# Projection and first attention unit: constants requested later, last stores ahead of operand loads on two queues, more fill products

**Profiler page.** How to read it: one execution, slowest core, us unless ns; L and a number is a source line. 1 busy time by engine, 2 the same in 40 slices (tenths; PEclk the granted TensorE clock), 3 DMA queues, 4 the chain that set the end, 5 groups by cost and what they waited for, 6 DMA issues and landing times. The chain is left out here.

```text
span 720.4 us, 13085 instructions; the slowest of 8 cores (712.1 to 720.4 us)
## 1 busy us (share of the span) xinstructions
PE 647.3 (90%) x4964; PEld 380.6 (53%) x4964; DVE 542.9 (75%) x735; ACT 433.9 (60%) x815; POOL 170.2 (24%) x328
## 2 busy tenths in 40 slices
PE   1789798899999999999999999879899799897987
PEld 1677343434434444344444444233588788686957
DVE  4795499988999989999998999291076787766632
ACT  2554148377788877888878888849536151633141
POOL 1450134211202222013121031270632322202020
PEclk9889799999999999999999999979899999998989
DMA  6959811192000840007400000660110000000000
GB/s 192 292 183 202 205 42 59 21 200 48 3 17 3 135 91 4 17 2 123 102 4 19 1 18 32 172 186 25 55 56 24 1 0 1 1 1 0 1 30 29
DMA packets 26214, 46.76 MB, mean 65 GB/s; under 512 B 7272, under 2 KB 13544, under 8 KB 24488
## 3 DMA queue, kind: packets, MB, share of 16 engines
q1 hardware_dynamic: 25288, 42.99, 24.6%
q10 hardware_dynamic: 864, 2.95, 1.3%
HBM read 29.54 MB, written 15.86 MB: 63 GB/s over the span
## 5 line engine op out<-in xcount | busy, mean ns | idle before, releaser
L989 ACT ACTIVATE prob<-p_score 128x512 f32<-128x512 f32 x510 | 277.1, 611 | 74.0 <-PE p_score L1013 65.5
L854 DVE TENSOR_REDUCE part_max<-p_peak 128x2 f32<-128x1024 f32 x224 | 267.5, 1216 | 27.3 <-PE p_peak L1047 25.0
L1047 PE MATMUL p_peak<-k_op,q_op 48*128 48x512 f32 (+3 forms) x640 | 195.6, 424 | 0.0
L1013 PE MATMUL p_score<-q_op,k_op 50*128 50x512 f32 (+3 forms) x601 | 189.4, 408 | 3.6 <-DVE part_max L854 1.5
L1075 PE MATMUL p_out<-prob,v_op 128*32 128x256 f32 (+3 forms) x2008 | 166.7, 410 | 0.9 <-ACT o_t L995 0.4
L1013 PEld LDWEIGHTS p_score<-q_op,k_op 50*128 50x128 f32 x601 | 87.6, 186 | 97.0 <-DVE part_max L854 49.9
L796 POOL TENSOR_SCALAR_AFFINE_SELECT prob<-prob 128x256 f32<-128x256 f32 (+1 forms) x112 | 52.0, 481 | 193.0 <-ACT prob L989 193.0
L1047 PEld LDWEIGHTS p_peak<-k_op,q_op 48*128 48x128 f32 x640 | 88.0, 187 | 14.2 <-issue 13.8
L1075 PEld LDWEIGHTS p_out<-prob,v_op 128*32 128x32 f32 x2008 | 41.3, 108 | 75.2 <-issue 39.3
L1758 PE MATMUL d_h<-x_t,up_half 128*128 128x512 f32 x288 | 74.4, 418 | 4.8 <-PEq L612 2.7
L1771 PE MATMUL d_y<-down_half,d_hidden 128*128 128x256 f32 x576 | 75.3, 292 | 3.6 <-DVE d_hidden L1497 3.6
(11 more groups left out here) (169 smaller groups left out, 677.1 us busy)
## 6 DMA issues: line engine op xcount, KB each, us to landing
q_op<-q_parts SPq DMA_DIRECT2D x18, 256.0 KB, 8.6
k_op<-k_parts SPq DMA_DIRECT2D x18, 256.0 KB, 8.6
q_parts<-a_parts SPq DMA_DIRECT2D x8, 512.0 KB, 6.4
k_parts<-a_parts SPq DMA_DIRECT2D x8, 512.0 KB, 10.0
ctx<-o_t SPq DMA_DIRECT2D x16, 256.0 KB, 2.0
x_early<-in_x SPq DMA_DIRECT2D x4, 512.0 KB, 7.8
num<-ctx SPq DMA_DIRECT2D x16, 128.0 KB
inv_rows<-inv SPq DMA_DIRECT2D x16, 128.0 KB
```

The lines of the kernel that those rows point to most:

```text
L854: dve.tensor_reduce(part_max[:, g, 2 * p:2 * p + 2, at], tile, AX.X, ALU.max)\
L989: act.activation(prob[:, i % ST.PBUF, par, :], bank_of(u, z, s, par), ACT.Exp, scale=SCALE)\
L1013: return pe.matmul(out[:, at:at + n], k_op[z][half(par, ROWS), p, kb * P:(kb + 1) * P], q_op[z][half(par, ROWS), p, q0:q0 + n], start=True ...
L1047: return pe.matmul(bank[:, at:at + n], q_op[y][half(par, PROD), p, q0:q0 + P], k_op[y][half(par, PROD), p, key:key + n], start=start, stop ...
```

**Old kernel.**

| what | us |
|---|---|
| median of 3 runs (lowest, highest) | 732.11 (728.7, 748.08) |
| profiled execution, its own time | 723.2 |
| span of the slowest core in it (cores 712.1 to 720.4) | 720.4 |
| TensorE matmul busy / VectorE / ScalarE / GpSimd | 647.3 / 542.9 / 433.9 / 170.2 |
| one peak reduction (L854, mean of 224) | 1.216 |
| VectorE's last split of q, k parts (L441), start and length | 63.26, 2.48 |
| operand loads of block 1 on SyncE's queue, first and last issue | 64.09, 72.27 |
| operand load by block, median from issue to landing | 4.7 to 4.8 |
| granted clock in 60 to 70, 70 to 80, 80 to 90, 90 to 100 us | 1.00, 0.78, 0.71, 1.00 |

**Reference program.**

```python
# x: (4, 2048, 256); 16 heads of 16; hidden 1024
x = x + attention(layernorm(x))      # causal softmax(q k^T / 4) v, then W_o, b_o
x = x + ffn(layernorm(x))            # W_exp, 10 butterfly stages, exact gelu, 10 stages, W_con
x = x + recurrent_mix(layernorm(x))  # decayed running sum, sigmoid gate, Wv, Wr, Wo
x = x + ffn(layernorm(x))            # the same weights

def butterfly(y, weights, dim):
    for stage in range(weights.shape[0]):
        s = 2 ** stage
        nb = dim // (2 * s)
        yr = y.reshape(*lead, nb, 2, s)
        a, b = yr[..., 0, :], yr[..., 1, :]
        w = weights[stage].reshape(nb, s, 2, 2)
        y = stack([w[..., 0, 0] * a + w[..., 0, 1] * b,
                   w[..., 1, 0] * a + w[..., 1, 1] * b], -2).reshape(*lead, dim)
    return y
```

**Patch.** Fills behind the projection go from 20 to 24; ahead of a peak of the lead there are two instead of one (with a constant product, or where the peak has a mask), and three instead of two elsewhere. The constants are asked for one or two blocks later, on SyncE's and ScalarE's queues; GpSimd multiplies the paths in blocks 2 and 3 instead of 0 and 1. Of the operand loads only block 0's stay ahead of the meeting; those of blocks 1 to 3 are issued behind it, one half by SyncE, the other by ScalarE.

```diff
--- before.py
+++ after.py
@@ -25,8 +25,8 @@
 NBLK = BATCH * BPS
 POSTS = NBLK // 2
 EPS = 1e-5
-GAP_FILL = 20
-LEAD_WARM = (0,), (0, 1)
+GAP_FILL = 24
+LEAD_WARM = (0, 1), (0, 1, 0)
 WARM_UNTIL = 10
 
 
@@ -314,7 +314,7 @@
         made = sem("a_made")
         rows_loaded = sem("a_rows_loaded")
         rows_added = sem("a_rows_added")
-        paths_loaded = sem("a_paths_loaded")
+        paths_loaded = [sem(f"a_paths_loaded{i}") for i in range(2)]
         path_step = sem("a_path_step")
         block = ctx.enter_context(nc.Block())
         x_tiles = w.x.rearrange("b (n j p) c -> (b n) p j c", n=BPS, p=P)
@@ -336,12 +336,13 @@
             sp.dma_start(k.w_raw[:], w.W_qkv).then_inc(k.w_loaded, 16)
             sp.dma_start(x_in[:, 1], x_tiles[1]).then_inc(x_loaded[1], 16)
 
-            def late_inputs():
-
-                for i in range(2):
-                    sp.dma_start(k.paths[:, i], w.path_weights[:, i]).then_inc(paths_loaded, 16)
-                for dst, i in ((k.row_bias[:, 0], 0), (k.row_bias[:, 1], 1), (k.bias_rest, 2)):
-                    sp.dma_start(dst, w.rows[0, i].unsqueeze(0).broadcast_to([P, D])).then_inc(rows_loaded, 16)
+            def late_inputs(j):
+
+                if 1 <= j < 3:
+                    sp.dma_start(k.paths[:, j - 1], w.path_weights[:, j - 1]).then_inc(paths_loaded[j - 1], 16)
+                if j == 1:
+                    for dst, i in ((k.row_bias[:, 0], 0), (k.row_bias[:, 1], 1), (k.bias_rest, 2)):
+                        sp.dma_start(dst, w.rows[0, i].unsqueeze(0).broadcast_to([P, D])).then_inc(rows_loaded, 16)
 
             def store(b, j):
                 t = b * BPS + j
@@ -365,15 +366,15 @@
             def body(b, j):
                 if not (b == BATCH - 1 and j >= BPS - 2):
                     load(b, j + 2) if j + 2 < BPS else load(b + 1, j + 2 - BPS)
-                if (b, j) == (0, 0):
-                    late_inputs()
+                late_inputs(j)
                 if (b, j) != (0, 0):
                     if j:
                         store(b, j - 1)
                     else:
                         store(b - 1, BPS - 1)
-                if j >= 2:
-                    first_unit(k, sp, j - 2)
+                if j == 2:
+                    for i in range(2):
+                        first_unit(k, sp, 0, i)
             sequences(sp, body)
             store(BATCH - 1, BPS - 1)
 
@@ -399,7 +400,7 @@
                     here = k.paths[:, which, :, path_columns(m)].rearrange("p t (r j) -> p t r j", r=2)
                     before = k.paths[:, which, :, path_columns(m - 1)]
                     if m == 1:
-                        pool.wait_ge(paths_loaded, 2 * 16)
+                        pool.wait_ge(paths_loaded[which], 16)
                     else:
                         pool.wait_ge(path_step, which * (LOW - 1) + m - 1)
                     pool.tensor_tensor(here, here, before.unsqueeze(2).broadcast_to([P, HT, 2, 2 ** m]), ALU.mult)\
@@ -419,8 +420,8 @@
                     k.inverse_std_of_input(pool, *((b, j + 2) if j + 2 < BPS else (b + 1, j + 2 - BPS)))
                 if (b, j) == (0, 1):
                     masks()
-                if j < 2:
-                    low_paths(j)
+                if j >= 2:
+                    low_paths(j - 2)
                 if j == 2:
                     pool.wait_ge(rows_loaded, 3 * 16)
                     pool.tensor_tensor(k.row_bias[:, 1], k.row_bias[:, 1], k.bias_rest, ALU.add).then_inc(rows_added, 1)
@@ -520,7 +521,7 @@
                         p_v[:, :, g * GH * HD:(g + 1) * GH * HD], ACT.Copy).then_inc(v_copied, 1)
                 if j < HIGH:
                     act.wait_ge(k.small_loaded, 3 * 16)
-                    if j == 0:
+                    if j == 1:
                         late_inputs()
                     wait(act, k.high_done[1], PAIRS * j)
                     first_products(k, act, k.down_x, j, DOWN_STAGES[j])
@@ -591,12 +592,12 @@
         .then_inc(k.loaded[z] if j is None else k.first_loaded[j], 16)
 
 
-def first_unit(k, sp, j):
-
-    sp.wait_ge(k.parts_stored[j % 2], 16 * 2 * CT * (j // 2 + 1))
-    apart(sp)
-    for i in range(ST.PIECES):
-        operand_load(k, sp, 0, 0, i, j)
+def first_unit(k, eng, j, which):
+
+    eng.wait_ge(k.parts_stored[j % 2], 16 * 2 * CT * (j // 2 + 1))
+    apart(eng)
+    for i in range(which, ST.PIECES, 2):
+        operand_load(k, eng, 0, 0, i, j)
 
 
 def ones_rows(k, sp, z):
@@ -698,8 +699,8 @@
 
         @block.sync
         def _(sp):
-            for j in range(BPS - 2, BPS):
-                first_unit(k, sp, j)
+            for j in range(1, BPS):
+                first_unit(k, sp, j, 0)
             for z in range(2):
                 ones_rows(k, sp, z)
 
@@ -945,6 +946,8 @@
 
             def matrices():
 
+                for j in range(1, BPS - 1):
+                    first_unit(k, act, j, 1)
                 act.activation(k.decay[:, 0], k.channel[:, 0], ACT.Exp).then_inc(decay_step, 1)
                 act.wait_ge(decay_step, 1)
                 act.activation(k.decay[:, 1], k.decay[:, 0], ACT.Exp, scale=-1.0).then_inc(decay_step, 1)
@@ -952,6 +955,7 @@
                     act.wait_ge(applied, t + 1)
                     act.activation(k.up_x[0][:, t], free_banks[t % 4][:, 0:D + 1], ACT.Copy).then_inc(up_copied, 1)
                 act.wait_ge(up_copied, HT)
+                first_unit(k, act, BPS - 1, 1)
                 for m in range(HIGH):
                     wait(act, k.high_done[0], PAIRS * m)
                     high_products(k, act, 0, k.up_x, m, UP_STAGES[m])
```

**Outcome.** Run time went up by 0.77%.

| | before | changed |
|---|---|---|
| all executions of the series, median (lowest, highest), us | 732.34 (717.83, 749.37), 20 | 727.67 (724.22, 762.65), 20 |
| ratio, changed to before, and its 95% interval | | 1.0077 [1.0045, 1.0110] |
| profiled execution: spans of the eight cores, median (range) | 714.2 (712.1 to 720.4) | 722.1 (713.5 to 727.0) |

The change made the kernel slower by 0.8%.

The account below looks back on a forecast made before the run. Bound by the projection on TensorE and its helpers, then the all-engine meeting, then the lead's alternating TensorE products and VectorE reductions. 6 + 2 - 5.6 gains about 2.5 us; with some more clock in the lead, 728 us, from 721 to 735.

Parts of the forecast that it names:

- The fills of the lead: Lead of the attention: another fill adds 0.21 us; 4.6 us on some 22 constant-product steps, about 1 us on the others.
- The meeting: Meeting of all engines ahead of the attention: comes near 71.5 us, 5 us earlier, with the operand loads behind it.
- The first five steps: Start of the lead: TensorE not idle, clock should not fall; these steps, 10.6 us before, lose about 3 us.
- Block 1's operand loads: Behind the meeting and last store: 4 us to issue on two queues, 4.7 to land, giving back part of the gain.
- the strongest one to the other side: Lead: block 1's loads land late, TensorE idles, its clock falls, fills cost all they can: 736 us; no separate chance given.
- The projection: Projection: path products no longer slow VectorE's 6.47 us of products, TensorE's 2.27 us wait can shrink; 2 us gained.
- the first term: Meeting and first five steps of the lead, less what block 1's loads give back: 6 us gained.

**Why the prediction was wrong.**

**Main cause.** The change wins 5.4 us at the meeting of all engines ahead of the attention (first fill behind the projection to the first peak's reduction: 12.2 us before, 6.8 changed), and operand loads that are now issued only behind that meeting take it all back: from the first fill to the ninth reduction both kernels need about 25.1 us. What is left is cost. The extra fills of the lead lengthen the rest of it, ninth reduction to the first exponential, from 47.3 to 51.4 us, and the projection grows by 1.2 us; that is the 0.8%. Both attention costs were seen by themselves. With the lead's fills alone put into the kernel before, the long stretch took 51.2 to 51.3 us on the four cores with full clock there: a step with a constant product goes from 1.28 to 1.49 us, since TensorE, not the 1.22 us reduction, already set its pace. With the loads of block 1, the first that the lead waits for, put back ahead of the last store, first to ninth reduction took 12.1 us on the four cores at full clock, against a median of 18.2 changed. The timed ratios of these two runs are too wide to tell (1.0027 [0.9964, 1.0090] and 0.9963 [0.9895, 1.0031]); it is the stretches of the lead that show it.

The fills cannot simply be taken out again, though. Taken alone out of the changed kernel they gave back some 4 us of the long stretch on two cores (47.3 and 47.5 us), but on the other six the granted clock stayed at 0.50 for 31 to 38 us in the lead (3.4 to 10.3 us in the changed kernel), and the timed ratio to the kernel before was 1.0062 [0.9995, 1.0130].

**The fills of the lead: about the right size, but not all that they do.** The prediction charged 5.6 us for them, by 0.21 us a step. Alone in the kernel before they cost 4.6 us from the sixth reduction to the first exponential at full clock (55.7 instead of 51.1). Over the cores with a mean clock of 0.96 or more the median span grew by 5.6 us (715.0 to 720.6), but that holds half clock behind the meeting too, so the exact match is partly luck. That the fills also shorten the half clock behind a wait was no term of the sum.

**The meeting: right.** It was forecast 5 us earlier, since the last store no longer stands behind twelve operand loads in SyncE's queue. From the first fill to the first peak's reduction the time fell by 5.4 us, and TensorE's idle time at the meeting from 6.18 to 0.33 us on the slowest cores. The first five steps ran at a granted clock of 1.00 as forecast: first to fifth reduction took 6.1 us instead of 8.3 on the slowest cores, a gain of 2.2 for the 3 that were forecast.

**Block 1's operand loads: this step failed.** The prediction let them take back about 2 of the 8 us counted for the meeting and the first steps, with 4 us of issues and 4.7 us to land. Of the 5.4 us won at the meeting and some 2 us won in the first steps, 0.3 was left at the ninth reduction: about 7 were taken back, under 1 of it the price of the extra fills in those steps. On the slowest core the product that needs them started 11.9 us after their first issue, and TensorE idled 3.5 us. The 4 us of issues were right; the landing was mis-sized. The 4.7 us is the median over the loads of all four blocks in the trace before, where those of block 1 took 6.1 us, those of block 2 (issued behind the meeting, as block 1's are now) 6.2 and the last block's 2.5. Behind the meeting of the changed kernel block 1's took 7.3 to 7.4, and the DMA share was 0.69 to 1.06 from 78 to 86 us, with the last store's 2 MB issued just ahead. The Trainium skill, page "DMA: Bandwidth & Descriptors", section "Queues, rings and completion order", says that SyncE's and ScalarE's queues each own one ring on each of the same 16 engines. The trace is in line with that: the loads issued from 60 to 95 us on SyncE's queue landed after a median of 6.9 us, those on ScalarE's after 7.2; no run put the loads behind the meeting on one queue alone. Then the cost came again as clock: behind the idle stretch TensorE was granted 0.50 until past 90 us, and sixth to ninth reduction took 7.3 us. With the twelve loads put back ahead of the last store that stretch took 4.5 us and first to sixth reduction 7.6 instead of 11.0, so the late loads cost 6.2 us, more than the 5.4 that the meeting gained; the stretch up to the first reduction grew to 8.3 to 9.2 us in that run, which leaves 3.8 to 4.7 us of gain. With 16 fills laid into the wait alone, 2.8 of these 6.2 us, those of the half clock, went. This is the way that the prediction had named as the strongest one to the other side (loads late behind the last store, TensorE idle, clock down, fills at full cost); it was given too little weight.

**The projection: wrong in sign.** A gain of 2 us was forecast, since GpSimd's path products would leave VectorE's products of block 0 alone. They did (6.47 to 3.25 us), but both sets of path products then lay beside block 1's products, which took 9.09 us; TensorE waited 4.4 us and ran block 3 at the lower clock level, 7.32 us instead of 5.63. First projection product to first fill grew by 1.2 us in the median (three of the eight cores lost nothing), and went back to 49.2 to 49.7 us with the constants as before (49.5). The prediction looked at the place that the path products left and not at the one to which they moved. The Trainium skill, page "SBUF — State Buffer", section "Who interferes with whom", says that a VectorE instruction with two SBUF inputs contends with a GpSimd instruction that reads SBUF; both are of that kind here, and the eight products took 3.25 us alone and 6.5 to 9.6 beside them.

**The sum.** Forecast: 6 (meeting, first steps and loads) + 2 (projection) - 5.6 (fills), faster by 2.5, and 728 us off a median of 732. Measured: 0.3 for the first term (5.4 won up to the first reduction, 1.6 lost from there to the sixth and 3.5 from the sixth to the ninth, with some of the fills' price in it), -1.2 for the second and -4.1 for the fills in the long stretch, with 0.5 more lost behind the first exponential; slower by 5.5 us, or 0.8%. That the median of all changed executions is 727.67 bears the forecast out by luck alone: the kernel became slower, and 728 was counted from 732, where the profiled execution's 723.2 us would have been the better start.

**What stays open.** With fills and loads both undone the savings did not add up: first fill to first exponential took 70.5 to 82.7 us on the six cores that were not at a lowered clock from the start (72.5 before). Part of it is explained: two cores lost clock at the meeting after 3.0 and 3.2 us of idling, and four more later, when VectorE waited for GpSimd, which had waited for the last store to land. What it would give to free GpSimd of that wait is not measured, and why the clock stays at 0.50 longer without the extra fills is not shown.

**What to carry to other kernels.**

Before adding fill work to a loop, read which engine sets the step: where TensorE already does (1.28 us against a reduction of 1.22), each fill is paid in full at every step. Filling the wait itself kept the clock up here; fills in the steps only shortened the half clock behind it, at 0.21 us a step. When a barrier is reached earlier, list what is now issued only behind it, and price that by the time to land beside the traffic in flight, and then by the clock that follows the wait. Take the landing time from loads issued in the same traffic, not from a median over all of them. A median over the cores that kept their clock hides what an edit costs the others: with the fills taken out only 12 of 80 cores kept a mean of 0.96 (45 of 168 of the kernel before, run beside it). And when work of one engine is moved out of another's way, look at what stands where it lands.

**What was not expected of the hardware.**

- An idle stretch of 3.5 us on TensorE was followed by a granted clock of 0.50 and steps of 2.73 us where 1.49 is usual; filling the stretch kept the clock at 1.00.
- Eight VectorE products of 128x256 with two SBUF inputs took 3.25 us alone and 6.5 to 9.6 us beside GpSimd's products.
- Twelve operand loads of 64 KB, six on each of two queues, needed 11.9 us from first issue to first use behind a store of 2 MB, although such a load of the same block had a median of 6.1 us to land before.
- Without the extra fills the granted clock stayed at 0.50 for 31 to 38 us in the lead on six of eight cores, on one of them with TensorE busy for 4.00 of every 4 us from 86 to 118; with them it came back after 3.4 to 10.3 us.
